# Counting two edge lists into one stored count block, in a four-layer graph network on one core

## The chip, the cores and the metric

The kernel runs on one core of a Trainium2 chip, as one program. The metric is the device time of one execution in microseconds (us). The kernel before has a median of 6248.3 us over three runs.

## What is computed

The reference is a graph network of four layers over 6250 nodes with 128 features and 106,250 directed edges (50,000 random pairs in both directions, and a loop at each node), sorted by destination. The change touches the third layer alone. Cut to what matters:

```python
h = x @ W_pre + b_pre
loop_mask = (src != dst).astype(h.dtype)[:, None]
for l in range(3):
    msgs = h[src] * loop_mask
    agg = jax.ops.segment_sum(msgs, dst, num_segments=N)
    x_neigh = agg @ W_conv[l] + b_conv[l]
    h = jnp.concatenate([x_neigh, h], axis=-1) @ W_upd[l] + b_upd[l]
    h = jax.nn.relu(h)
```

So each of three passes sums, for every node, the states of its neighbours. The same edges serve all three passes; only the state differs.

## The kernel before

**Blocks and counts.** The nodes are 49 blocks (BLKS) of 128. For a block of sources and a block of destinations a 128x128 matrix of counts says how many edges run from each source to each destination. The summed states of a block of destinations are then matmuls of the state with these matrices. Destinations are taken in groups of four blocks (SPAN), so that a matmul has 512 moving columns; there are 13 groups (GRPS), the last with one block only. The state is held as three bf16 terms that sum up to the f32 value (`terms`, in the fronts of slab_h, slab_a and slab_b), so each count matrix is multiplied three times.

**How counts are made.** The edges of a pair of blocks stand in a list of at most 128 edges, one per partition. Pairs of blocks that are equal or neighbours (NEAR: 0, 1, -1) may have more edges and have a second list. For one item VectorE compares a table of lane numbers with the numbers of an edge's source and destination and writes one-hot rows for four block pairs at once (line 1847, 128x1024 bf16, in a ring of three `spare` buffers). TensorE multiplies the one-hots of the sources with those of the destinations, one 128x128 matmul per block pair (line 1908, into bs_c). ScalarE evicts the 128x512 counts as bf16 into a ring in SBUF (line 1947, into `rings`).

**The items.** The work of a group is a row of items. Items 0 to 48 are the 49 source blocks (`pair_numbers`). Items 49, 50 and 51 are the second lists of the near pairs (`near_numbers`), one item for each member of NEAR: ITEMS is 52. An ordinary item is three adding matmuls of 512 columns (line 1892, into bs_a). A near item has another source block for each destination block, and so is 4 x 3 = 12 matmuls of 128 columns (line 1896).

**The passes.** In the first pass (`once` = 13 x 52 = 676 items) the counts are made, used and stored to the DRAM tensor `adjacency`. In the second and third pass they are loaded again. Stores and loads are chunks of KEEP = 4 items, issued by SyncE (lines 1986 and 1992) from and into a ring of AHEAD = 6 chunks. A load waits for the sums of the chunk that its place held six chunks before; the first loads wait for all stores.

**The order of the work.** `block_sums` writes out one loop over t by hand for each engine, with t counting items. PE counts item t and then adds up item t - 2. VectorE may make the one-hots of item t when the counts of item t - 3 are built. At fixed distances after the end of a group (`ended(t, after)`) come the group's evacuation (ScalarE, line 1955), the update with two f32 matmuls (lines 1920 and 1921), the Relu (line 1960), the transposes back (line 1931), and the split into terms (ScalarE lines 1966 and 1972, VectorE lines 1861 and 1868, at 16 and 20 items after the group's end). The stage before this one, `first_state`, makes the first state and writes the table of lane numbers (`lane2`) behind the last block of slab_b.

Of the kernel before, what the change touches and what calls it, by code (L numbers as in the profile page):

```python
# [20 lines left out]
BF16 = mybir.dt.bfloat16  # L21
# [6 lines left out]
P = 128  # L28
# [32 lines left out]
SPAN = 4  # L61
GRPS = -(-BLKS // SPAN)
NEAR = (0, 1, -1)
ITEMS = BLKS + len(NEAR)
KEEP = 4
AHEAD = 6
WINDOWS = 25 + len(NEAR)
PASSES = 3
NOBLOCK = 63 << 21
# [68 lines left out]
def gnn(nc, io, out):  # L138
    with ExitStack() as ctx:
# [8 lines left out]
        def sem(name):  # L148
            in_use.append(nc.alloc_semaphore(name=name))
            return in_use[-1]  # L150
# [1289 lines left out]
        def pair_numbers(g):  # L1440


            return late_bf[:, g * 2 * LATE:(g + 1) * 2 * LATE].rearrange("p (i e) -> p i e", e=8)

        def near_numbers(g):

            return late_bf[:, GRPS * 2 * LATE:].rearrange("p (g n e) -> p g n e", n=len(NEAR), e=8)[:, g]
# [257 lines left out]
        narrow = lambda g: P if g == GRPS - 1 else SPAN * P  # L1705
        state_t, agg_s = slab_acc[:, 0:BLKS * P], slab_acc[:, BLKS * P:BLKS * P + SPAN * P]
        remainder = slab_a[:, BLKS * P:BLKS * P + SPAN * P]
        lane2 = slab_b[:, BLKS * P:BLKS * P + P].bitcast(BF16).rearrange("p (l e) -> p l e", e=2)

        def terms(parity):  # L1710

# [98 lines left out]
        def block_sums():  # L1810
# [1 line left out]

            hot_ready, built, counted, summed = (sem(f"bs_{n}") for n in ("hot", "built", "counted", "summed"))
            taken, updated, relued, back = (sem(f"bs_{n}") for n in ("taken", "updated", "relued", "back"))
            high, left, middle, low = (sem(f"bs_{n}") for n in ("high", "left", "middle", "low"))
            stored, loaded = ([sem(f"bs_{n}{r}") for r in range(AHEAD)] for n in ("stored", "loaded"))
# [1 line left out]
            chunks = once // KEEP  # L1820
            LAG = 2
            span = lambda g: slice(g * SPAN * P, g * SPAN * P + narrow(g))
            hot = [a[:, :].bitcast(BF16).rearrange("p (x l e) -> p x l e", x=4, e=2) for a in spare]
            lanes = lane2.unsqueeze(1).to_broadcast([P, 4, P, 2])
            kept = rings[:, 0:AHEAD * KEEP * SPAN * P // 2].bitcast(BF16).rearrange("p (r f) -> p r f", f=SPAN * P)

# [5 lines left out]
            with ExitStack() as local, nc.Block() as block:  # L1832
# [5 lines left out]
                def _(dve):  # L1838
                    def body(dve):
                        for t in range(PASSES * once + 30):  # L1840
                            if t < once:
                                g, i = divmod(t, ITEMS)
                                if t >= 3:
                                    dve.wait_ge(built, t - 2)
                                numbers = pair_numbers(g)[:, i, :] if i < BLKS else near_numbers(g)[:, i - BLKS, :]
                                numbers = numbers.rearrange("p (x e) -> p x e", e=2).unsqueeze(2)
                                dve.tensor_tensor(hot[t % 3], lanes, numbers.to_broadcast([P, 4, P, 2]),  # L1847
                                                  ALU.is_equal).then_inc(hot_ready, 1)
                            q = ended(t, 16)
                            if q is not None:  # L1850
# [23 lines left out]
                def _(pe):  # L1874
                    def body(pe):
                        def add_up(t):
                            q, i = divmod(t, ITEMS)
                            n, g = divmod(q, GRPS)
                            w = narrow(g)
                            if n == 0:  # L1880
                                pe.wait_ge(counted, t + 1)
                            else:
                                chunk = t // KEEP - chunks
                                pe.wait_ge(loaded[chunk % AHEAD], 16 * (chunk // AHEAD + 1))
                                if g == 0 and i < BLKS and i % SPAN == 0:
                                    pe.wait_ge(low, (n - 1) * GRPS + i // SPAN + 1)
                            if i == 0 and q >= 2:
                                pe.wait_ge(taken, q - 1)
                            counts = kept[:, t % (AHEAD * KEEP), :]
                            for k, part in enumerate(terms(n % 2)):  # L1890
                                if i < BLKS:
                                    last = pe.matmul(ap[q % 2][:, 0:w], part[:, i * P:(i + 1) * P], counts[:, 0:w],  # L1892
                                                     start=(i == 0 and k == 0), stop=False)
                                for u in range(w // P if i >= BLKS else 0):
                                    b = min(max(0, g * SPAN + u + NEAR[i - BLKS]), BLKS - 1)
                                    last = pe.matmul(ap[q % 2][:, u * P:(u + 1) * P], part[:, b * P:(b + 1) * P],
                                                     counts[:, u * P:(u + 1) * P], start=False,
                                                     stop=(i == ITEMS - 1 and k == 2 and u == w // P - 1))
                            last.then_inc(summed, 1)

                        for t in range(PASSES * once + 30):
                            if t < once:
                                g = t // ITEMS
                                pe.wait_ge(hot_ready, t + 1)
                                if t >= 2:
                                    pe.wait_ge(counted, t - 1)
                                for u in range(narrow(g) // P):
                                    last = pe.matmul(cp[t % 2][:, u * P:(u + 1) * P], hot[t % 3][:, u // 2, :, u % 2],  # L1908
                                                     hot[t % 3][:, 2 + u // 2, :, u % 2], start=True, stop=True)
                                last.then_inc(built, 1)  # L1910
                            if LAG <= t < PASSES * once + LAG:
                                add_up(t - LAG)
# [469 lines left out]
```

## Time and profile before

| | us |
|---|---|
| median of three runs (lowest, highest) | 6248.3 (6248.07, 6255.58) |
| the profiled execution, its own time | 6244.44 |
| its span in the profile | 6241.4 |
| TensorE busy in the span | 4684.1 |
| VectorE busy | 3888.5 |
| ScalarE busy | 2901.7 |
| the stage of the change, from its first one-hots to its last adding matmul | 3304.3 to some 4814 |

Busy times are of the whole span, over stages with different limits, so they don't say what bounds the touched stage. A matmul's shown duration is longer than the time to the next matmul's start, since matmuls are pipelined: read the spacing of the starts. "PEld" is TensorE's weight load.

### The profile page before, as it was taken

How to read it: one execution, taken by the hardware profiler on the slowest of the kernel's cores; microseconds unless marked ns; L12 is line 12 of the kernel's file. 1: busy time of each engine (PE TensorE's matmuls, PEld its weight loads, DVE VectorE, ACT ScalarE, POOL GpSimd, SP SyncE). 2: the span in 40 equal slices, each digit the busy share in tenths (PEclk: the TensorE clock that was granted, in tenths of full speed). 3: DMA queues.
4: the chain of work that ended last, by engine and by line, in shares of the span. 5: the costliest groups of instructions: out<-in, count | busy, mean ns of one | idle time of the engine just before them, and what ended most of it. 6: DMA issues, size and time to landing. Idle time of an engine off the chain costs nothing. (4 is left out here: it accounts for less than half of the span.)

```text
span 6241.4 us, 131196 instructions
## 1 busy us (share of the span) xinstructions
PE 4684.1 (75%) x34493; PEld 3765.7 (60%) x34494; DVE 3888.5 (62%) x12908; ACT 2901.7 (46%) x6046; POOL 3083.4 (49%) x3290
## 2 busy tenths in 40 slices
PE   0003777777772787777739999999998599999997
PEld 0002677777762777777725665445444488888886
DVE  8884666666657776777777777100000588888887
ACT  4001444444441444444426666000000499999997
POOL 3660777777764677777700000000000178888885
PEclk9998999999995899999969999999999799999998
DMA  1001222222242122222202333556555244444444
GB/s 36 1 2 44 53 54 54 54 54 54 54 44 52 44 53 53 53 53 53 53 5 114 143 143 152 203 191 207 199 191 171 80 143 140 139 139 140 138 138 118
DMA packets 347635, 594.93 MB, mean 95 GB/s; under 512 B 76767, under 2 KB 222128, under 8 KB 347216
## 3 DMA queue, kind: packets, MB, share of 16 engines
q1 hardware_dynamic: 237024, 348.44, 16.5%
q0 software_dynamic: 110192, 242.20, 16.0%
q14 instruction: 314, 2.57, 0.1%
q8 instruction: 105, 1.72, 0.1%
HBM read 483.72 MB, written 107.48 MB: 95 GB/s over the span
## 5 line engine op out<-in xcount | busy, mean ns | idle before, releaser
L1317 POOL DMA_INDIRECT rings<-tab,stage_idx x1840 | 1787.9, 972 | 583.2 <-issue 559.3
L1288 POOL DMA_INDIRECT rings<-tab,stage_idx x880 | 912.7, 1037 | 238.5 <-issue 199.8
L1278 POOL COPY stage_idx<-dst_idx 128x4 int32 (+1 forms) x220 | 87.8, 399 | 1793.9 <-POOLq L2188 1792.6
L1616 ACT ACTIVATE slab_b<-a_x 128x512 f32<-128x512 f32 x460 | 274.7, 597 | 1356.5 <-PE a_x L1584 1342.3
L1582 PE MATMUL a_x<-quarter,rings 128*128 128x128 f32 x3680 | 858.5, 317 | 0.0
L1523 DVE SCALAR_TENSOR_TENSOR slab_acc<-slab_acc,slab_b,a_o 128x129 f32 x1840 | 637.9, 347 | 346.9 <-PE a_o L1602 263.2
L1581 PE MATMUL a_x<-far_bf,slab_b 128*128 128x128 bf16 x1840 | 417.3, 227 | 546.8 <-DVE slab_b L1509 287.7
L1584 PE MATMUL a_x<-own,quarter 128*128 x3680 | 754.1, 289 | 0.0
L1892 PE MATMUL bs_a<-rings,slab_h 128*128 128x512 bf16 (+1 forms) x1911 | 701.5, 369 | 12.5 <-DMA rings<-adjacency 12.5
L1892 PE MATMUL bs_a<-rings,slab_b 128*128 128x512 bf16 (+1 forms) x1911 | 701.9, 369 | 0.0
L1892 PE MATMUL bs_a<-rings,slab_a 128*128 128x512 bf16 (+1 forms) x1911 | 701.7, 369 | 0.0
L1582 PEld LDWEIGHTS a_x<-quarter,rings 128*128 128x128 f32 x3680 | 594.9, 203 | 25.8
L1584 PEld LDWEIGHTS a_x<-own,quarter 128*128 128x128 f32 x3680 | 596.8, 204 | 0.0
L1625 ACT ACTIVATE slab_b<-slab_b 128x128 f32<-128x128 f32 x1840 | 582.9, 390 | 14.9 <-DVE slab_b L1557 14.7
L1581 PEld LDWEIGHTS a_x<-far_bf,slab_b 128*128 128x128 bf16 x1840 | 189.1, 103 | 616.9 <-issue 491.8
L1847 DVE TENSOR_TENSOR spare<-slab_b,late 128x1024 bf16<-128x1024 bf16 x676 | 455.7, 691 | 119.9 <-PE bs_c L1908 117.8
L2131 PE MATMUL g_z<-w_edge,slab_h 128*128 128x256 f32 x1760 | 527.1, 381 | 0.0
L1602 PE MATMUL a_o<-rings,slab_b 128*128 128x129 f32 x3680 | 498.2, 279 | 0.0
L1947 ACT ACTIVATE rings<-bs_c 128x512 bf16<-128x512 f32 (+1 forms) x676 | 387.0, 573 | 203.5 <-PE bs_c L1908 200.9
L1602 PEld LDWEIGHTS a_o<-rings,slab_b 128*128 128x128 f32 x3680 | 462.2, 197 | 0.0
L1542 DVE CUSTOM_DVE_ANT_0 slab_b<-a_x,slab_b 128x128 f32<-128x128 f32 x1840 | 424.4, 285 | 19.6 <-ACT slab_b L1616 15.3
L2134 PEld LDWEIGHTS g_z<-slab_a,slab_h 128*128 128x128 f32 x1760 | 335.2, 190 | 45.5
(426 smaller groups left out, 9740.8 us busy)
## 6 DMA issues: line engine op xcount, KB each, us to landing
rings<-adjacency SPq DMA_DIRECT2D x338, 512.0 KB
adjacency<-rings SPq DMA_DIRECT2D x169, 512.0 KB, 2.6
rings<-in_edge SPq DMA_DIRECT2D x880, 64.0 KB
rings<-tab,stage_idx POOLq DMA_INDIRECT x2720
tab<-rings SPq DMA_DIRECT2D x52, 131.0 KB, 2.2
tab<-rings SPq DMA_DIRECT2D x26, 256.0 KB, 2.1
grouped<-slab_acc POOLq DMA_INDIRECT x245, 2.1
out<-slab_x SPq DMA_DIRECT2D x1, 3072.0 KB
```

The source lines that it names most:

```text
L1288: pool.indirect_dma_start(out=place[:, before, k, :], out_offset=None, in_=table, in_offset=bass.IndirectOffsetOnAxis(ap=stage[:, before, ...
L1317: pool.indirect_dma_start(out=place[:, r, k, :], out_offset=None, in_=table, in_offset=bass.IndirectOffsetOnAxis(ap=stage_idx[:, half * AR ...
L1523: dve.scalar_tensor_tensor(acc, acc, decay[(rr - 4) % 5][:, k:k + 1], op[r][:, k, 0:D + 1], ALU.mult, ALU.add).then_inc(merged, 1)
L1542: last = dve.tensor_tensor_reduce(out=score[c][:, k, :], in0=xp[c][:, k, :], in1=score[c][:, k, :], scale=1.0, scalar=FLOOR, op0=ALU.add, ...
L1581: pe.matmul(xp[r][:, k, :], mask[r][:, k, :], far_bf[:], start=True, stop=False)
L1582: pe.matmul(xp[r][:, k, :], ring[:, rr, k, D + 1:D + 2].to_broadcast([P, P]), quarter[:], start=False, stop=False)
L1584: last = pe.matmul(xp[r][:, k, :], quarter[:], own[:, bass.ds(block_of[k], 1)].to_broadcast([P, P]), start=False, stop=True)
L1602: last = pe.matmul(op[c][:, k, 0:D + 1], prob_t[c][:, k, :], ring[:, (rr - 3) % ARING, k, 0:D + 1], start=True, stop=True)
L1625: act.activation(prob[c][:, k, :], score[c][:, k, :], ACT.Exp, bias=minus[c][:, k:k + 1], scale=1.0 - SLOPE)
L1847: dve.tensor_tensor(hot[t % 3], lanes, numbers.to_broadcast([P, 4, P, 2]), ALU.is_equal).then_inc(hot_ready, 1)
L1892: last = pe.matmul(ap[q % 2][:, 0:w], part[:, i * P:(i + 1) * P], counts[:, 0:w], start=(i == 0 and k == 0), stop=False)
L2131: pe.matmul(zp[c][:, k, :], edge_t[c][:, k, :], weights["edge"][:, :], start=True, stop=False)
```

## The change

The second lists of the near pairs are no longer items. Their one-hots are made three at a time, once a group, before item `first_near(g) - 3`, into the tails of slab_h, slab_b and slab_x (`hot_near`). The tails are written again only when the counts of the last near pair of the group before are built. Where item i and destination block u are near, PE's counting matmul of that pair is followed by a second one, which accumulates the second list's counts on the same 128 columns of PSUM. The stored count block then holds both lists. ITEMS is 49, an item is always three adding matmuls, and the first pass has 637 items. A chunk is 7 items and the ring holds 3 chunks. The table of lane numbers moves from the tail of slab_b to the first columns of the weight tile "l0", which is no longer needed by then.

```diff
-ITEMS = BLKS + len(NEAR)
-KEEP = 4
-AHEAD = 6
+ITEMS = BLKS
+KEEP = 7
+AHEAD = 3
...
-        lane2 = slab_b[:, BLKS * P:BLKS * P + P].bitcast(BF16).rearrange("p (l e) -> p l e", e=2)
+        lane2 = weights["l0"][:, 0:P].bitcast(BF16).rearrange("p (l e) -> p l e", e=2)
...
-            hot = [a[:, :].bitcast(BF16).rearrange("p (x l e) -> p x l e", x=4, e=2) for a in spare]
+            one_hots = lambda a: a.bitcast(BF16).rearrange("p (x l e) -> p x l e", x=4, e=2)
+            hot = [one_hots(a[:, :]) for a in spare]
+            hot_near = [one_hots(slab[:, BLKS * P:BLKS * P + SPAN * P]) for slab in (slab_h, slab_b, slab_x)]
+            first_near = lambda g: max(0, g * SPAN - 1)
+            last_near = lambda g: min(BLKS - 1, g * SPAN + SPAN)
...
                                 g, i = divmod(t, ITEMS)
+                                in_pairs = lambda a: a.rearrange("p (x e) -> p x e", e=2).unsqueeze(2).to_broadcast(
+                                    [P, 4, P, 2])
+                                if i == max(0, first_near(g) - 3):
+                                    if g:
+                                        dve.wait_ge(built, (g - 1) * ITEMS + last_near(g - 1) + 1)
+                                    for n in range(len(NEAR)):
+                                        dve.tensor_tensor(hot_near[n], lanes, in_pairs(near_numbers(g)[:, n, :]),
+                                                          ALU.is_equal).then_inc(near_ready, 1)
                                 if t >= 3:
                                     dve.wait_ge(built, t - 2)
-                                numbers = pair_numbers(g)[:, i, :] if i < BLKS else near_numbers(g)[:, i - BLKS, :]
-                                numbers = numbers.rearrange("p (x e) -> p x e", e=2).unsqueeze(2)
-                                dve.tensor_tensor(hot[t % 3], lanes, numbers.to_broadcast([P, 4, P, 2]),
+                                dve.tensor_tensor(hot[t % 3], lanes, in_pairs(pair_numbers(g)[:, i, :]),
                                                   ALU.is_equal).then_inc(hot_ready, 1)
...
-                                if g == 0 and i < BLKS and i % SPAN == 0:
+                                if g == 0 and i % SPAN == 0:
                                     pe.wait_ge(low, (n - 1) * GRPS + i // SPAN + 1)
...
                             for k, part in enumerate(terms(n % 2)):
-                                if i < BLKS:
-                                    last = pe.matmul(ap[q % 2][:, 0:w], part[:, i * P:(i + 1) * P], counts[:, 0:w],
-                                                     start=(i == 0 and k == 0), stop=False)
-                                for u in range(w // P if i >= BLKS else 0):
-                                    b = min(max(0, g * SPAN + u + NEAR[i - BLKS]), BLKS - 1)
-                                    last = pe.matmul(ap[q % 2][:, u * P:(u + 1) * P], part[:, b * P:(b + 1) * P],
-                                                     counts[:, u * P:(u + 1) * P], start=False,
-                                                     stop=(i == ITEMS - 1 and k == 2 and u == w // P - 1))
+                                last = pe.matmul(ap[q % 2][:, 0:w], part[:, i * P:(i + 1) * P], counts[:, 0:w],
+                                                 start=(i == 0 and k == 0), stop=(i == BLKS - 1 and k == 2))
                             last.then_inc(summed, 1)
...
                                 if t >= 2:
                                     pe.wait_ge(counted, t - 1)
+                                i = t % ITEMS
+                                if i == first_near(g):
+                                    pe.wait_ge(near_ready, (g + 1) * len(NEAR))
                                 for u in range(narrow(g) // P):
-                                    last = pe.matmul(cp[t % 2][:, u * P:(u + 1) * P], hot[t % 3][:, u // 2, :, u % 2],
-                                                     hot[t % 3][:, 2 + u // 2, :, u % 2], start=True, stop=True)
+                                    twice = i - (g * SPAN + u) in NEAR
+                                    to = cp[t % 2][:, u * P:(u + 1) * P]
+                                    last = pe.matmul(to, hot[t % 3][:, u // 2, :, u % 2],
+                                                     hot[t % 3][:, 2 + u // 2, :, u % 2], start=True, stop=not twice)
+                                    if twice:
+                                        second = hot_near[NEAR.index(i - (g * SPAN + u))]
+                                        last = pe.matmul(to, second[:, u // 2, :, u % 2],
+                                                         second[:, 2 + u // 2, :, u % 2], start=False, stop=True)
                                 last.then_inc(built, 1)
```

## Rows read from the trace of the kernel before

**Rows 1.** The span in 40 slices of 156 us: busy tenths and TensorE's granted clock.
```profile
PE   0003777777772787777739999999998599999997
PEclk9998999999995899999969999999999799999998
```

**Rows 2.** Busy time by stretch: from:to, us, busy (instructions), clock, DMA share, GB/s.
```profile
3300.00:3920.00 620.00, 604.24 (x4998) 368.82 (x4999) 472.43 (x705) 407.79 (x727) 0.00 (x0) 0.97 0.37 146
3920.00:4820.00 900.00, 887.33 (x4911) 444.30 (x4909) 26.33 (x41) 48.40 (x81) 0.00 (x0) 0.99 0.58 197
...
3350.00:3880.00 530.00, 528.46 (x4404) 323.26 (x4402) 402.70 (x596) 360.86 (x618) 0.00 (x0) 1.00 0.36 144
```

**Rows 3.** Timeline, PE, pass two, end of a wide group: start us, us, instruction.
```profile
3990.41 0.38 PE L1892 MATMUL bs_a<-rings,slab_b 128*128 128x512 bf16 x1
3990.63 0.39 PE L1896 MATMUL bs_a<-rings,slab_h 128*128 128x128 bf16 x4
...
3992.64 0.38 PE L1892 MATMUL bs_a<-rings,slab_h 128*128 128x512 bf16 x1
```

**Rows 4.** Line 1896: one of its three terms: count, ns min/median/max.
```profile
L1896 PE MATMUL bs_a<-rings,slab_h x441: 217/219/314, 3351.7 to 4813.1; 128*128 128x128 bf16 x147
```

**Rows 5.** Timeline, first pass, ordinary items, VectorE and PE.
```profile
3500.37 0.69 DVE L1847 TENSOR_TENSOR spare<-slab_b,late 128x1024 bf16<-128x1024 bf16 x1 [0.18 <-PE bs_c L1908]
...
3500.82 0.39 PE L1908 MATMUL bs_c<-spare 128*128 128x128 bf16 x4
...
3501.24 0.69 DVE L1847 TENSOR_TENSOR spare<-slab_b,late 128x1024 bf16<-128x1024 bf16 x1 [0.18 <-PE bs_c L1908]
...
3501.69 0.39 PE L1908 MATMUL bs_c<-spare 128*128 128x128 bf16 x4
```

**Rows 6.** Timeline, PE, first pass: the first and the one after the near items.
```profile
3351.68 0.39 PE L1896 MATMUL bs_a<-rings,slab_h 128*128 128x128 bf16 x4
...
3354.37 0.38 PE L1892 MATMUL bs_a<-rings,slab_h 128*128 128x512 bf16 x1
```

**Rows 7.** Timeline, last group of the first pass: VectorE, and PE's weight load.
```profile
3897.55 15.13 DVE L1847 TENSOR_TENSOR spare<-slab_b,late 128x1024 bf16<-128x1024 bf16 x25
...
3898.29 0.10 PEld L1908 LDWEIGHTS bs_c<-spare 128*128 128x128 bf16 x1 [0.26 <-DVE spare L1847]
```

**Rows 8.** Timeline, PE, last group of pass two.
```profile
4363.82 0.23 PE L1892 MATMUL bs_a<-rings,slab_h 128*128 128x128 bf16 x1 [0.42 <-DMA rings<-adjacency]
4363.89 0.22 PE L1892 MATMUL bs_a<-rings,slab_a 128*128 128x128 bf16 x1
...
4365.09 0.23 PE L1892 MATMUL bs_a<-rings,slab_h 128*128 128x128 bf16 x1 [0.42 <-DMA rings<-adjacency]
...
4367.65 0.39 PE L1892 MATMUL bs_a<-rings,slab_h 128*128 128x512 bf16 x1 [0.44 <-DMA rings<-adjacency]
```

**Rows 9.** VectorE's subtraction (timeline); PE's waits for one-hots, 3350 to 3880.
```profile
3415.43 0.69 DVE L1861 TENSOR_TENSOR slab_a<-bs_t,slab_h 128x512 f32<-128x512 f32 x1 [0.42 <-ACT slab_h L1966]
...
PEld bs_c L1908 <- DVE spare L1847: 6.9, 11, 0.6
```

**Rows 10.** Timeline, start of the stage.
```profile
3305.06 1.21 PE L1908 MATMUL bs_c<-spare 128*128 128x128 bf16 x8 [5.69 <-DVE spare L1847]
```

**Rows 11.** Timeline, SyncE's and PE's, from pass one to pass two.
```profile
3913.37 0.32 SPq L1986 DMA_DIRECT2D adjacency<-rings  x1
3916.03 9.20 SPq L1992 DMA_DIRECT2D rings<-adjacency  x7
...
3919.58 0.61 PE L1892 MATMUL bs_a<-rings,slab_h 128*128 128x512 bf16 x1 [5.60 <-DMA rings<-adjacency]
3919.99 0.63 PE L1892 MATMUL bs_a<-rings,slab_a 128*128 128x512 bf16 x1
...
3925.47 0.38 PE L1892 MATMUL bs_a<-rings,slab_b 128*128 128x512 bf16 x1
```

**Rows 12.** Busy time by stretch (columns of rows 2), around the end of pass one.
```profile
3897.00:3911.00 14.00, 14.00 (x94) 7.98 (x94) 14.00 (x25) 6.47 (x24) 0.00 (x0) 0.50 0.56 226
```

More of the change, by code:

```diff
@@ L1810, in block_sums @@
         def block_sums():
-            hot_ready, built, counted, summed = (sem(f"bs_{n}") for n in ("hot", "built", "counted", "summed"))
+            hot_ready, near_ready = sem("bs_hot"), sem("bs_near")
+            built, counted, summed = (sem(f"bs_{n}") for n in ("built", "counted", "summed"))
             taken, updated, relued, back = (sem(f"bs_{n}") for n in ("taken", "updated", "relued", "back"))
```

## The prediction

> **What bounds the kernel now.** I read the 40 slices first, to find the stage that the change touches. It runs from about 3304 to 4814 us, and TensorE is at nine tenths in nearly all of those slices at a high clock [rows 1]. Then I read the busy time by stretch. The first pass (3300 to 3920) has PE busy 604 of 620 us, VectorE 472 and ScalarE 408. Passes two and three (3920 to 4820) have PE busy 887 of 900 us, with the other two engines nearly idle and the DMA engines at a share of 0.58 [rows 2]. So PE's instruction stream is the time of this stage, and whatever leaves it should come off the end. Nothing outside the stage is touched. What is left is to price a matmul, and to find where PE is *not* the bound.
>
> In passes two and three one wide matmul (512 columns) starts each 0.217 us. The near items of one group are 36 matmuls of 128 columns between 3990.63 and 3992.64: 2.01 us, or 0.0558 us each [rows 3]. There are 3 x 441 of them in the stage, 441 to a pass [rows 4]: 36 in each of twelve wide groups and 9 in the last.
>
> In the first pass an ordinary item takes 0.87 us: four counting matmuls and three wide ones, 4 x 0.056 + 3 x 0.216 = 0.87. VectorE starts a one-hot each 0.87 us too, but each start follows an idle 0.18 us that the counting matmul ends, so VectorE follows PE [rows 5]. The near items run at the narrow price here as well: from 3351.68 to 3354.37 there are 36 adding and 12 counting matmuls, 2.69 / 48 = 0.056 us [rows 6].
>
> The last group (one block of destinations) is different. In the first pass VectorE makes 25 one-hots back to back in 15.13 us, 0.605 us each, and PE waits 0.26 us at each of them: VectorE is the bound [rows 7]. In passes two and three, PE waits there for loads: pieces of four items arrive each 1.27 us while PE needs 0.67 us for one [rows 8].
>
> **Part 1: near matmuls leave passes two and three.** Twelve groups x 2.01 us x two passes = 48.2 us off a PE that is busy throughout. In the last group the 9 matmuls go under loads that bound it: 0 there.
>
> **Part 2: near matmuls leave the first pass.** Twelve groups x 36 x 0.0558 = 24.1 us off. The counting of the near lists is not saved but moved: 12 second matmuls a group (11 in the first, 2 in the last) in place of 12. So 0, within 0.2 us. They now accumulate on the 128 columns that the matmul just before wrote. The adding matmuls of the last group do exactly this, and at the high clock they are 0.056 us apart as well [rows 8], so I price them the same. The 39 evictions that ScalarE loses save nothing, since it is idle a third of the pass. In the last group VectorE makes 49 + 3 one-hots as before it made 52: 0.
>
> **Part 3: the three near one-hots come as a burst.** VectorE must put three between two ordinary ones, and all that is queued behind them on it is the next one-hot and, twice a group, a subtraction. The triple buffer allows this much lead: a one-hot that starts at 3501.24 is for the third count after the one that began at 3500.82, at 3500.82 + 3 x 0.87 = 3503.44, with its weight load some 0.2 us earlier, at 3503.2. With the burst the sequence is back to back from the previous start: 3500.37 + 4 x 0.605 + 0.69 = 3503.48 [rows 5, 7]. So PE is held some 0.3 us. For eleven groups this is 3.3 us. Groups 5 and 6 have their burst at items 16 and 20, where VectorE also serves the last group's update; PE already waits some 0.6 us for a one-hot there once a group, 11 times in 530 us [rows 9]. I add 0.75 us for each of these two. In the last group VectorE is the bound in any case: 0. In the first group the burst stands before the very first one-hot, when PE has nothing else: 3 x 0.605 = 1.8 us, behind the 5.7 us it waits there now [rows 10]. Together 1.8 + 3.3 + 1.5 = 6.6 us. The ends are 0 and the whole burst at each of 13 groups, 13 x 1.82 = 23.6 us. I take the value worked out from the starts since all its members have rows.
>
> **Part 4: chunks of seven items, a ring of three.** Between pass one and pass two PE stands 5.60 us: the last store goes out at 3913.37, the first load at 3916.03, and PE starts at 3919.58 [rows 11]. Seven items take 7/4 x 1.27 = 2.2 us to move where four took 1.27 [rows 8], so the store and the first load are each 0.95 us longer: +1.9 us (ends 0 and 4). The clock is at its lower level on both sides of this gap already (1.2 GHz: 0.50 from 3897 to 3911 [rows 12], and starts 0.42 us apart after it [rows 11]), so a longer gap costs no more there. In steady running PE eats a chunk in 7 x 0.65 = 4.5 us, and two loads are in flight or landed behind it; a load alone takes 3.55 + 0.95 = 4.5 us (estimate from rows 11 and 8), half of the 9 us that it has. So 0. In the last group of passes two and three I followed the ring: a load goes out when the chunk three before is summed, and one lands each 2.2 us. The group and the first item of the next come out at about 15.9 us, against 4351.5 to 4367.65, some 16.1 us, before. I take 0 (ends: 1 us gained, 6 us lost, each pass). The smaller ring (21 items, not 24) and the shorter list (49, not 52) cancel.
>
> Moving the lane table costs the same copy. The change of register use and of the order of waits on SP is nothing that PE reads.
>
> **The sum.** -48.2 - 24.1 + 6.6 + 1.9 = -63.8 us, against the profiled run of 6244.44 us (span 6241.4). That run lies 3.9 us below the median of 6248.3; carried over to the median, 6248.3 - 64 = 6184 us.
>
> **Where a page prices it otherwise.** By the trace, 0.0558 us is the spacing of a narrow matmul with its own weight load [rows 3]. The Trainium skill (TensorE: Matmul & The Clock Gate, Back-to-back issue gap) has about 81 ns for such pairs in a real kernel and 131 ns at 512 columns. By it, parts 1 and 2 would give 36 x 36 x 0.081 = 105 us in place of 72. The trace disagrees on both widths (0.056 and 0.217 us), and it decides.
>
> **Rivals.** *A: the bursts cost their full length.* If VectorE's lead is already spent when a burst comes, PE stands 1.8 us thirteen times: 6248 - 64 + 17 = 6201. For it: the stall of 0.6 us per group shows that the lead can be spent [rows 9]. Against it: the 0.18 us of idle before every ordinary one-hot, which rebuilds it. 0.08.
>
> *B: the clock falls at the bursts.* If PE's gaps dropped the clock at each of eleven bursts, PE would run some 14 wide matmuls at 0.425 in place of 0.217 us as it does after the gap between the passes [rows 11], 2.9 us each, 32 us together: 6216. Against it: eleven stalls of 0.6 us stand in a stretch with a granted clock of 1.00 [rows 2, 9]. The same page of the Trainium skill (A second HAM failure mode: psum-queue depth-cycling) says that frequent small idles between groups of matmuls make the clock swing between its levels; this trace does not bear it out for gaps of this size. 0.04.
>
> *C: the passes are bound by loads after all.* Then only part 2 is gained: 6248 - 24 + 9 = 6233. Against it: a DMA share of 0.58, and no wait for a load inside the wide groups. 0.03.
>
> *D, slower: the one-hots lose their packed rate.* Every one of the 676 reads the lane table, which moves from slab_b to the tail of a weight tile, and 39 write to the tails of slabs. A subtraction of 512 f32 elements takes 0.69 us [rows 9], as a one-hot of 1024 bf16 does [rows 5], so unpacked elements cost twice as much: about 1.14 us a one-hot. VectorE would bound the first pass with 676 x 1.14 + 13 x 1.2 = 786 us in place of 608: +178 - 46 = +132, or 6380. It decides from about 0.95 us a one-hot, where 676 of them and the subtractions eat all that PE gives back. Against it: type, steps and width of the operands stay. 0.03.
>
> **How the numbers follow.** The forecast 0.82, A 0.08, B 0.04, C 0.03, D 0.03. The range reaches down to all costs at zero and 2 us gained in the last groups (-48.2 - 24.1 - 2 = -74: 6174, and 2 for scatter) and up past A with the ends of part 4 in it: 6172 to 6210. A measurement of this kernel can tell about 0.2% (12 us) from no change. All but D are faster by more than that; some doubt on what I don't see goes to "same". Faster 0.95, same 0.02, slower 0.03.
>
> **What the profile will show.** Right: the line of narrow adding matmuls is gone; the stretch from the first load to the end of pass three is 46 to 50 us shorter, the first pass 15 to 20 us; PE's waits for one-hots rise by 5 to 8 us, one short one per group; the gap between passes is about 7.5 us; one-hots stay at 0.605 us back to back. Wrong: one-hots above 0.87 us, a granted clock below 1 inside the wide groups of the first pass, waits for loads inside wide groups, or waits for one-hots above 20 us in sum over what they are.

## The result and the profile after

The changed kernel takes 6190.99 us (median of four runs, 6189.49 to 6191.38), the kernel before 6251.24 us beside it: a ratio of 0.9904, 95% interval 0.989 to 0.9917. That is 60 us faster. The prediction had 64 us (6248.3 to 6184, a ratio of 0.9898).

| | before | after |
|---|---|---|
| median, us | 6251.24 | 6190.99 |
| profiled execution, own time | 6244.44 | 6191.31 |
| its span | 6241.4 | 6189.6 |
| TensorE busy | 4684.1 | 4621.7 |
| stage, first one-hot to last adding matmul | 1508.9 | 1449.9 |

The two spans are only 52 us apart, and the two stages 59. The difference lies ahead of the stage: its first one-hot comes at 3310.4 instead of 3304.3, behind code that differs only in the place of the lane table. Over the fourteen profiles of this case the first count of this stage came between 3297.8 and 3312.9 us. This scatter is why the experiments are read from the stage inside one profile, and the medians only beside it.

The same stretches as in [rows 2] and [rows 12], in the changed kernel (from:to, us, then PE, PEld, DVE, ACT, POOL busy with instructions, granted clock, DMA share, GB/s):

```profile
3310.00:3900.00 590.00, 578.40 (x4553) 343.13 (x4553) 462.48 (x700) 384.73 (x686) 0.00 (x0) 0.98 0.35 142
3907.00:4761.00 854.00, 840.43 (x4025) 396.23 (x4026) 26.02 (x40) 48.04 (x80) 0.00 (x0) 0.99 0.57 195
3350.00:3860.00 510.00, 507.59 (x3999) 300.30 (x3997) 395.33 (x596) 341.36 (x585) 0.00 (x0) 1.00 0.34 140
```

PE is still busy throughout, with some 880 fewer matmuls in passes two and three. The clock is at 1.00 in the wide groups of the first pass, bursts or not.

The line that answers to [rows 4] is gone. In its place stands the second counting matmul, 49 + 48 + 48 = 145 of them, as worked out; and the timeline shows that a pair of counting matmuls on the same 128 columns starts 0.06 us apart:

```profile
L1922 PE MATMUL bs_c<-slab_h x49: 217/220/308, 3313.0 to 3897.7; 128*128 128x128 bf16 x49
L1922 PE MATMUL bs_c<-slab_x x48: 217/219/308, 3313.2 to 3897.1; 128*128 128x128 bf16 x48
L1922 PE MATMUL bs_c<-slab_b x48: 218/219/308, 3313.7 to 3865.0; 128*128 128x128 bf16 x48
```
```profile
3411.77 0.22 PE L1918 MATMUL bs_c<-spare 128*128 128x128 bf16 x1
3411.83 0.22 PE L1922 MATMUL bs_c<-slab_h 128*128 128x128 bf16 x1
3411.89 0.22 PE L1918 MATMUL bs_c<-spare 128*128 128x128 bf16 x1
3411.95 0.22 PE L1922 MATMUL bs_c<-slab_x 128*128 128x128 bf16 x1
```

A burst in an ordinary group, on VectorE's timeline and on that of PE's weight loads. It runs at 0.60 us a one-hot, and PE's next weight load has an idle time of 0.41 us before it. It starts 0.28 us later than the spacing of the ones before (3404.44, 3405.32) would have it. Its matmul starts only 0.07 us late, since it usually stands 0.2 us behind its weight load and here starts with it:

```profile
3403.33 0.69 DVE L1858 TENSOR_TENSOR spare<-w_l,late 128x1024 bf16<-128x1024 bf16 x1 [0.19 <-PE bs_c L1918]
3403.94 0.68 DVE L1854 TENSOR_TENSOR slab_h<-w_l,late 128x1024 bf16<-128x1024 bf16 x1
3404.54 0.69 DVE L1854 TENSOR_TENSOR slab_b<-w_l,late 128x1024 bf16<-128x1024 bf16 x1
3405.14 0.68 DVE L1854 TENSOR_TENSOR slab_x<-w_l,late 128x1024 bf16<-128x1024 bf16 x1
3405.74 3.69 DVE L1858 TENSOR_TENSOR spare<-w_l,late 128x1024 bf16<-128x1024 bf16 x6
```
```profile
3406.48 0.23 PEld L1918 LDWEIGHTS bs_c<-spare 128*128 128x128 bf16 x4 [0.41 <-DVE spare L1858]
```

The gap between the passes, which was 5.60 us in [rows 11]. SyncE's part and PE's part:

```profile
3898.34 0.32 SPq L2000 DMA_DIRECT2D adjacency<-rings  x1
```
```profile
3903.04 1.28 SPq L2006 DMA_DIRECT2D rings<-adjacency  x3
```
```profile
3907.66 0.61 PE L1902 MATMUL bs_a<-rings,slab_h 128*128 128x512 bf16 x1 [8.70 <-DMA rings<-adjacency]
```

The last store took 4.7 us to be done (two of the stores before it 3.5) where it took 2.66, and the first load landed after 4.6 us where it took 3.55.

The last group of pass two, to be held against [rows 8]. It begins at 4315.49 and ends with the start at 4335.79, 20.3 us; before it took 16.1:

```profile
4321.30 0.23 PE L1902 MATMUL bs_a<-rings,slab_h 128*128 128x128 bf16 x1 [0.77 <-DMA rings<-adjacency]
4323.49 0.23 PE L1902 MATMUL bs_a<-rings,slab_h 128*128 128x128 bf16 x1 [0.84 <-DMA rings<-adjacency]
4326.75 0.29 PE L1902 MATMUL bs_a<-rings,slab_h 128*128 128x128 bf16 x1 [1.91 <-DMA rings<-adjacency]
4331.24 0.23 PE L1902 MATMUL bs_a<-rings,slab_h 128*128 128x128 bf16 x1 [0.44 <-DMA rings<-adjacency]
4335.79 0.39 PE L1902 MATMUL bs_a<-rings,slab_h 128*128 128x512 bf16 x1 [3.20 <-DMA rings<-adjacency]
```

A chunk should have come each 2.2 us. It did once, at 4323.49; then it was 3.3 us, 4.5 for two, and 4.55 for the last. The clock has a part in the last one. The chunk begun at 4326.75 took PE 2.1 us, the ones at 4321.30 and 4323.49 took 1.1 (the granted clock was 0.52 from 4327 to 4330, and 1.00 from 4321 to 4324). The load that waits for its sums went out at 4329.20, and the last piece came only at 4335.79.

### The profile page after: what moved, and what is told of

The parts are those of the page before. It is cut to its first block and busy times, and to the rows that moved or that the text cites. A ratio compares the mean times of both kernels' runs of the same rounds, so it can differ in the third digit from the quotient of the medians.

```text
span 6189.6 us, 128187 instructions
## 1 busy us (share of the span) xinstructions
PE 4621.7 (75%) x33168; PEld 3703.9 (60%) x33169; DVE 3880.4 (63%) x12908; ACT 2880.2 (47%) x6007; POOL 3082.4 (50%) x3290
## 5 line engine op out<-in xcount | busy, mean ns | idle before, releaser
L1858 DVE TENSOR_TENSOR spare<-w_l,late 128x1024 bf16<-128x1024 bf16 x637 | 425.7, 689 | 107.7 <-PE bs_c L1918 95.6
L1961 ACT ACTIVATE rings<-bs_c 128x512 bf16<-128x512 f32 (+1 forms) x637 | 364.7, 573 | 204.6 <-PE bs_c L1918 185.9
```

What stands on the lines that cost most here:

```text
L1858: dve.tensor_tensor(hot[t % 3], lanes, in_pairs(pair_numbers(g)[:, i, :]), ALU.is_equal).then_inc(hot_ready, 1)
```

## The experiments

All of them are read in the same way. From each profile's timeline I took the stage apart: the first pass from its first counting matmul to its last adding one, the gap to the first adding matmul of pass two, the wide groups of passes two and three, and their last groups (from the last wide matmul before to the next wide one, or to the end). Where the record of a pass's first matmul is missing in the trace (e1 to e8), the start of its weight load, 0.4 us ahead of the first matmul shown, is taken. In kernels that keep the near adding matmuls, those of the group before fall into the last column, 2.0 us a pass, and 44.2 us into the column of wide groups.

```
us              first pass    gap  wide groups 2+3  last groups 2+3   stage
before              608.61   5.91           856.62            36.97  1508.1
after               585.72   9.01           814.06            38.54  1447.3
e1 old ring         585.74   7.77           811.08            31.95  1436.5
e2 before, ring     608.46   7.81           856.36            50.22  1522.9
e3 near out 2+3     608.56   5.80           815.46            32.68  1462.5
e5 near out 1       595.72   6.16           855.41            37.06  1494.4
e4 spread           585.09   8.08           814.00            39.20  1446.4
e6 burst once       581.85   9.27           812.24            36.69  1440.1
e7 early loads      585.52   7.70           811.23            38.54  1443.0
e8 tight            585.67   6.82           813.17            26.01  1431.7
e9 short            576.09   9.91           813.31            40.54  1439.9
e10 loads first     585.96   0.31           810.31            36.15  1432.7
e11 small chunks    586.07   6.81           813.74            33.85  1440.5
e12 together        576.14   1.72           810.05            25.82  1413.7
```

The six kernels with the ring and last groups of the changed kernel (after, e4, e6, e7, e9, e10) show how far a column is to be trusted: their last groups take 36.2 to 40.5 us together, and their wide groups 810.3 to 814.1. Most of the scatter of the wide groups is the clock. After the gap between the passes PE's starts are at the low spacing for 3.3 to 6.2 us (e10 and e12, with hardly a gap, apart). After the last group of pass two they are at it in six of the fourteen profiles, the changed kernel's among them, and at the high one in the rest.

Each kernel has one profile, and the ratios of the runs bear the stages out only in part. For e2 both say 15 us slower. For the eleven others the ratio gives 5 to 14 us less off the kernel before than the stage does, and for e1, e5, e6 and e11 the stage's figure lies just outside the interval. Beside the experiments the kernel before was timed but not profiled, and the changed kernel was not timed, so why the two differ stays open. A difference between two rows of the table is one profile against one.

My theory, M, was that of the prediction: PE's stream is the time, a narrow matmul is worth 0.056 us of it, and what the changed kernel missed of 64 us went to the larger chunks.

**What is a near adding matmul worth?** Two kernels from the kernel before. `n` is the pass; e5 has `if not n and not (...)` in place of the condition:

```diff
                                 for u in range(w // P if i >= BLKS else 0):
+                                    if n and not (k == 2 and u == w // P - 1):
+                                        continue
                                     b = min(max(0, g * SPAN + u + NEAR[i - BLKS]), BLKS - 1)
```

e3, left out in passes two and three:

> The kernel before without the near adding matmuls in passes two and three (11 of 12 in each near item are left out, so the second lists are missing from these sums). Theory M (a narrow matmul is worth 0.0558 us on a stream that is bound by PE): 33 x 24 x 0.0558 = 44.2 us faster, the stretch from the first load to the last sum from 893.6 to about 849.5, ratio 0.9929. Rival C (loads bound the passes): clearly less, waits for loads inside wide groups.

e5, left out in the first pass:

> The kernel before without the near adding matmuls in the first pass alone (11 of 12 per near item left out; the near items still have their one-hots, counts and eviction). Theory M with PE as the bound throughout: 33 x 12 x 0.0558 = 22.1 us faster. But a near item then is four counting matmuls and one adding one, 0.28 us of PE, against 0.605 us of VectorE for its one-hot: if VectorE takes over in these three items, the lead of three items is spent and PE waits some 1 us per group, so only 10 to 14 us come off. I expect the second, about 12 us, ratio 0.998.

Measured: e3 takes 45.6 us off the stage (ratio 0.9942, 0.9926 to 0.9959, some 36 us), against 44.2 expected; rival C falls. e5 takes 12.9 us off the first pass and 13.8 off the stage, where 10 to 14 were expected (but by the ratio only 0 to 12: 0.9991, 0.9981 to 1.0), so VectorE does take over when the near items keep their one-hots and lose their sums. In the wide groups of e5's first pass PE waits for one-hots twice as often as in [rows 9]:

```profile
PEld bs_c L1910 <- DVE spare L1847: 13.2, 22, 0.6
PE bs_c L1910 <- DVE spare L1847: 4.7, 11, 0.4
```

This says something about the change: it gets the full 2 us per group in the first pass because it also moves the one-hots away from three items with little matmul work.

**What does the new ring cost?** e1 gives the changed kernel the old ring, e2 the kernel before the new one. A pass doesn't divide into these chunks, so both pad it:

```diff
-            chunks = once // KEEP
+            chunks = -(-once // KEEP)
+            place_of = lambda t: t // once * chunks * KEEP + t % once
+            done_by = lambda c: c // chunks * once + min(once, (c % chunks + 1) * KEEP)
...
-                            sp.wait_ge(summed, (c + chunks - AHEAD + 1) * KEEP)
+                            sp.wait_ge(summed, done_by(c + chunks - AHEAD))
```

> The changed kernel with the old ring (chunks of 4 items, 6 of them; a pass is padded to 640 item places, so its last chunk holds one item). Theory M (what the changed kernel fell short of -64 us went to the larger chunks): the gap between pass one and two falls from 8.7 us back to 5.6 or less (the last store has one item's work behind it), the last groups of passes two and three from 20.4 and 17.9 us to about 15.5 each, so 7 to 10 us under the changed kernel, a ratio to the kernel before of 0.9888 or so. Rival (the loss lies in the bursts of one-hots or in longer sums): within 2 us of the changed kernel, 0.9904.

> The kernel before with the new ring alone (chunks of 7 items, 3 of them, a pass padded to 679 item places). Theory M: the gap between the passes grows by 3 us, the last groups by 1 to 4 us each: 6 to 9 us slower than before, ratio 1.001 to 1.0015. Rival: no difference. In the wide groups both say that no load is waited for.

e1: stage 10.8 us shorter than the changed kernel's, 6.6 of it in the last groups, 3.0 in the wide groups (within their scatter), 1.2 in the gap (ratio to before 0.9902, 0.9886 to 0.9919: on the medians alone it could not be told from the changed kernel). e2: 14.7 us longer, more than expected, 13.3 of it in the last groups and 1.9 in the gap, and slower on the medians too (1.0024, 1.0014 to 1.0034). So the ring costs 8 to 15 us (8 is e1 without its wide groups), most of it in the last groups, 7 and 13 us. With the old ring, chunks of four arrive each 1.27 us here as they did before:

```profile
4311.15 0.23 PE L1904 MATMUL bs_a<-rings,slab_h 128*128 128x128 bf16 x1 [0.42 <-DMA rings<-adjacency]
4312.42 0.23 PE L1904 MATMUL bs_a<-rings,slab_h 128*128 128x128 bf16 x1 [0.42 <-DMA rings<-adjacency]
4313.70 0.23 PE L1904 MATMUL bs_a<-rings,slab_h 128*128 128x128 bf16 x1 [0.44 <-DMA rings<-adjacency]
```

The stretches show why: with the old ring (first fence, e1) the DMA engines are full, with the new one (second fence, changed kernel) they are not all the time, and the clock falls. Over the whole last group they moved 304 GB/s (4315.49 to 4335.79), and 375 in e1 (4304 to 4318).

```profile
4305.00:4310.00 5.00, 2.57 (x38) 2.05 (x39) 0.18 (x1) 0.00 (x0) 0.00 (x0) 1.00 1.01 368
4310.00:4315.00 5.00, 2.76 (x39) 2.12 (x40) 0.00 (x0) 0.28 (x1) 0.00 (x0) 1.00 1.02 406
```
```profile
4325.00:4330.00 5.00, 3.25 (x31) 3.07 (x32) 0.00 (x0) 0.00 (x0) 0.00 (x0) 0.66 0.90 346
4330.00:4335.00 5.00, 2.15 (x36) 1.80 (x33) 0.00 (x0) 0.28 (x1) 0.00 (x0) 1.00 0.90 268
4335.00:4340.00 5.00, 4.21 (x12) 1.56 (x13) 0.00 (x0) 0.00 (x0) 0.00 (x0) 0.67 0.75 300
```

e11 keeps the room of 21 items and cuts it into seven chunks of three (KEEP = 3, AHEAD = 7, padded as above):

> The changed kernel with its 21 item places cut into 7 chunks of 3 items instead of 3 chunks of 7 (padded to 639 item places). Theory: the last groups of passes two and three lose by the size of the piece that must be summed before the next load goes out, so that only two loads are in flight and the DMA engines fall to a share of 0.90; then small chunks bring what the old ring of 6 x 4 brought: last groups from 20.5 and 18.0 us to 17.4 and 14.6 or less, the stage 9 to 12 us shorter. Rival (the loss is the smaller room, 21 instead of 24 items): 3 to 5 us.

It lies between the two: the stage is 6.9 us shorter, 4.7 in the last groups and 2.2 in the gap (0.991, 0.9893 to 0.9926). By these single profiles the cut is worth more than half of the ring's cost and the room the rest; with a scatter of 2 us either way in the last groups I don't split it more finely.

**What does a burst cost?** e4 spreads it, e6 leaves it out after the first group:

```diff
-                                if i == max(0, first_near(g) - 3):
+                                for n in range(len(NEAR)):
+                                    if i == max(0, first_near(g) - 6 + 2 * n):
...
```
```diff
-                                if i == max(0, first_near(g) - 3):
+                                if i == 0 and g == 0:
```

> The changed kernel with the three near one-hots of a group made at three places, two items apart, instead of in one burst (in the first group they stay together). Theory M (a burst holds PE 0.2 to 0.3 us in an ordinary group and 0.7 to 1.2 in groups 5 and 6): PE's waits for one-hots in the wide groups fall by 2 to 4 us, the time by as much. Rival A (the bursts cost their full 1.8 us): 15 to 20 us faster.

> The changed kernel with near one-hots in the first group alone; the later groups count with those of the first (their second lists are left out). It takes 36 of the 39 near one-hots off VectorE. Theory M: 2 to 4 us off in the wide groups, and 3 x 0.605 = 1.8 us in the last group, which VectorE bounds: 4 to 6 us together. Rival A: 20 us.

e6's first pass is 3.9 us shorter: 2.1 in the wide groups and 1.8 in the last, which is 3 x 0.605. e4 gets 0.6 us of it where 2 to 4 were expected: spreading the three hardly helps. Rival A falls.

Where the 2.1 us are can be read item by item, since ScalarE evicts the counts of each item once. Held against e6, the changed kernel loses 0.1 us at each burst in groups 1, 2 and 8 to 11, nothing in 3 and 4, 0.4 in groups 5 and 6 each, and 1.0 in group 7. So three groups take 1.8 of the 2.1 us. In group 7 the burst comes three one-hots after VectorE's second operation for the last group's update, with the lead not built up again:

```profile
3653.31 0.69 DVE L1879 TENSOR_TENSOR slab_b<-slab_a 128x512 bf16<-128x512 f32 x1 [1.32 <-ACT slab_a L1986]
3653.92 1.89 DVE L1858 TENSOR_TENSOR spare<-w_l,late 128x1024 bf16<-128x1024 bf16 x3
3655.73 0.68 DVE L1854 TENSOR_TENSOR slab_h<-w_l,late 128x1024 bf16<-128x1024 bf16 x1
```
```profile
3658.27 0.40 PE L1918 MATMUL bs_c<-spare 128*128 128x128 bf16 x4 [0.81 <-DVE spare L1858]
```

The ratios (e4 0.9911, 0.9895 to 0.9928; e6 0.9913, 0.9897 to 0.993) don't tell such small parts.

**What is in the gap between the passes?** e7 relaxes the wait of the first loads. e10 also puts two of them ahead of the last store in SyncE's program:

```diff
                             if c < AHEAD:
-                                for r in range(AHEAD):
-                                    sp.wait_ge(stored[r], 16 * len(range(r, chunks, AHEAD)))
+                                r = (c + chunks) % AHEAD
+                                sp.wait_ge(stored[r], 16 * len(range(r, chunks, AHEAD)))
```
```diff
+                        for c in range(chunks - 1):
+                            store(c)
+                        for c in range(AHEAD - 1):
+                            load(c)
+                        store(chunks - 1)
+                        for c in range(AHEAD - 1, (PASSES - 1) * chunks):
+                            load(c)
```

> The changed kernel, where each of the first three loads waits for the stores of its own place of the ring only, not for all stores. Theory M (the gap of 8.7 us between pass one and two is the last store, 4.7 us, and then the first load, 4.6 us): the first load goes out some 8 us before the end of the pass and is there in time, the gap falls to 0 to 2 us; 7 to 9 us faster. The clock: PE starts the pass at its lower level all the same.

> As the run with early loads, but SyncE issues the first two loads ahead of the last store. Theory M, mended (in the run with early loads SyncE still had the first load behind the last store in its program, and PE waited while that store and three loads shared the DMA engines at a share of 1.0): the first load now goes out a dozen items before the pass ends and is there in time; the gap falls from 9.0 us to 0 to 2.5 us, the stage by 6.5 to 9 us. Rival (the gap is the price of the first load from DRAM whenever it is issued): still 7 to 8 us.

e7 missed: the gap fell by 1.3 us only. The ratio is that of the changed kernel (0.9904, 0.9887 to 0.992). The loads could not pass the last store in SyncE's own order. Two went out at 3887.78 and 3889.43, right behind it (issued at 3887.34), and the third at 3891.87, when it was done. The DMA engines were busy all the way until PE's first weight load at 3895.34, nearly full at the end:

```profile
3892.00:3894.00 2.00, 0.00 (x0) 0.00 (x0) 0.00 (x0) 0.00 (x0) 0.00 (x0) 0.50 0.97 391
3894.00:3896.00 2.00, 0.25 (x1) 0.28 (x3) 0.00 (x0) 0.00 (x0) 0.00 (x0) 0.50 1.01 419
```

From the first load's issue to its landing they moved 355 GB/s, 2.7 MB, where a chunk has 0.9. So in this version the gap is mostly bytes moved ahead of or beside the first chunk, not a wait on a semaphore. e10 bears that out. Its first load goes out at 3885.56 and the gap is gone: 0.31 us from start to start. And PE comes back to the high clock 0.7 us after its first wide matmul, where the changed kernel runs at the low one for 5.9 us:

```profile
3891.55 0.31 PE L1902 MATMUL bs_a<-rings,slab_b 128*128 128x128 bf16 x1
3891.86 0.61 PE L1902 MATMUL bs_a<-rings,slab_h 128*128 128x512 bf16 x1
3892.26 0.49 PE L1902 MATMUL bs_a<-rings,slab_a 128*128 128x512 bf16 x1
3892.58 0.38 PE L1902 MATMUL bs_a<-rings,slab_b 128*128 128x512 bf16 x1
3892.80 0.38 PE L1902 MATMUL bs_a<-rings,slab_h 128*128 128x512 bf16 x1
```

The stage is 14.6 us shorter (0.9893, 0.9877 to 0.991): 8.7 from the gap, 3.8 from the wide groups and 2.4 from the last groups. The last two are within their scatter: e7, with a gap of 7.7 us, has 2.8 of the 3.8 us as well, since PE's clock came back earlier there than in the changed kernel and was not lost behind the last group of pass two. That the missing gap itself is worth more than about 1 us of clock is not shown.

**What bounds the last group?** e8 moves only the used columns of its chunks, e9 makes only the used one-hots:

```diff
+            tight = lambda c: c % chunks >= (GRPS - 1) * ITEMS // KEEP
+
+            def kept_at(t):
+                at, w = t % (AHEAD * KEEP) * SPAN * P, SPAN * P
+                if tight(t // KEEP):
+                    at, w = t // KEEP % AHEAD * KEEP * SPAN * P + t % KEEP * P, P
+                return kept_all[:, at:at + w]
```
```diff
+                                xs = slice(0, 4, 2 if g == GRPS - 1 else 1)
...
-                                dve.tensor_tensor(hot[t % 3], lanes, in_pairs(pair_numbers(g)[:, i, :]),
+                                dve.tensor_tensor(hot[t % 3][:, xs, :, :], lanes, in_pairs(pair_numbers(g)[:, i, :]),
```

> The changed kernel, where the chunks of the last group (12 per cent of a pass's items but only 128 of 512 columns used) are stored and loaded without the unused columns, a quarter of the bytes. Theory M: the last groups of passes two and three are bound by PE again, 49 x 0.168 us and the update, 12 to 13 us instead of 20.4 and 17.9; the gap falls by the shorter last store, 2 us: 13 to 15 us faster. Rival (the last groups wait for latency or for the update chain, not for bytes): under 5 us.

> The changed kernel, where VectorE makes only the two of four pairs of one-hot rows that the last group (one block of destinations) uses. Theory M (VectorE bounds the last group of the first pass, 52 one-hots x 0.605 us = 31.5 of its 31.8 us, which is why nothing of the near items came off there): a one-hot takes about 0.34 us, the group 17 to 20 us, 12 to 14 us faster. Rival (PE at its lower clock takes over: 4 matmuls x 0.104 and a handshake, 0.5 us an item): 5 us faster.

e8: 15.7 us off the stage, 12.5 in the last groups, 2.2 in the gap (0.9887, 0.987 to 0.9903), so these groups waited for bytes. e9: the last group of the first pass falls from 31.8 to 21.8 us, 10 us where 12 to 14 were expected (0.9902, 0.9886 to 0.9919). Of the 10 us the stage keeps 7.5, the gap and the last groups being longer in this profile by 0.9 and 2.0, within their scatter. In the group's second half VectorE is still the bound, at 0.335 us a one-hot, as 21 of them back to back show. In its first ten us (the first of the two stretches below) VectorE is busy for 6.6 us only and waits for PE's counts, while PE also does the f32 matmuls of the last group's update; so the group is longer than 52 one-hots. The clock stays at 1.00, where the changed kernel has 0.50 in the second half of this group:

```profile
3867.75 7.12 DVE L1861 TENSOR_TENSOR spare<-w_l,late 128x512 bf16<-128x512 bf16 x21
```
```profile
3855.00:3865.00 10.00, 8.72 (x79) 5.49 (x77) 6.64 (x18) 5.98 (x21) 0.00 (x0) 1.00 0.54 220
3865.00:3875.00 10.00, 8.85 (x104) 6.21 (x105) 9.52 (x28) 7.29 (x27) 0.00 (x0) 1.00 0.77 313
```

e12 has e8, e9 and the order of e10:

> The changed kernel with the three things together: the last group's chunks stored and loaded without unused columns, its short one-hots, and the first two loads ahead of the last store. By theory M the parts add up, since they lie in different stretches: 14 to 16 us (last groups and last store) + 12 to 14 + 6 to 8 less 2 that the store is counted twice: stage 30 to 36 us shorter than the changed kernel's 1447, ratio to the kernel before about 0.985. Rival (one limit takes over from another, as the first load from the last store): 20 us.

The stage takes 1413.7 us, 33.6 less than in the changed kernel: 9.6 in the first pass, 7.3 in the gap, 4.0 in the wide groups and 12.7 in the last groups. The parts add up nearly: by themselves e8, e9 and e10 gave 15.7 + 7.5 + 14.6 = 37.8, and 30 to 36 were expected. The median is 6152.47 us (6140.38 to 6154.1), a ratio of 0.9859 to the kernel before, interval 0.9843 to 0.9875. It leaves nothing of the computation out and is faster than both kernels; the changed kernel's own interval begins at 0.989.

## Why the prediction came out

By its own steps, in us of the stage from the first one-hot on (-59.0 measured, -63.8 forecast):

**Part 1, near matmuls out of passes two and three, -48.2.** Right. In the wide groups the column falls by 42.6. The near items of 22 groups in it are 44.2, less 1.6 that pass three gives back to the clock (0.67 in the stretch from 4335, above). e3 shows the same by itself.

**Part 2, near matmuls out of the first pass, -24.1, and part 3, bursts, +6.6.** The forecast for both is -17.5, the profile has -22.9 from the first count on and +1.8 ahead of it, -21.1. The mechanism was right, the bursts were priced too high. In the wide groups they cost 2.1 us (e6) where I had 3.3 + 1.5: 0.1 for an ordinary burst in place of 0.3, because I took the weight load's delay for that of its matmul. The two that meet the update cost 0.4 each where I had 0.3 + 0.75, and a third one, in group 7, costs 1.0, which I had not seen. The 1.8 in the first group came as worked out. (-24.1 + 2.1 is 0.9 short of the -22.9. The rest lies in the first group, which fell from 47.4 to 43.9 us, 1.5 more than its near matmuls. PE runs there at the low spacing for 6.0 us before and 3.75 after. In the four kernels with the old near items this is 5.1 to 6.0 us, in the ten others 3.7 to 4.2. Why it differs is open.) In the last group the 49 + 3 one-hots cost what 52 did: 31.8 us with the burst, 30.0 without it.

**Part 4, the ring, +1.9.** This is the term that was mis-sized. The gap cost 3.1 in place of 1.9: besides the longer transfers, the last store took 1 us more than its bytes explain (two earlier ones of the same size took 3.5). And "in the last group I followed the ring ... I take 0" was wrong. The two last groups went from 33.0 (37.0 less the near items in that column) to 38.5, +5.6. The hand count let one chunk land each 2.2 us; the trace has 3.3 and 4.5 us between some. With three chunks a load goes out only when seven items are summed, two are in flight at most, and the engines fall to a share of 0.90; PE's low clock at one chunk held the last load back for another us. "The smaller ring and the shorter list cancel" failed by the size of the first: in the last groups alone it is 6.6 us by e1 and 13.3 by e2. That the shorter list gave the rest back is argued, not shown. The end that I had kept for it, 6 us a pass, did hold it.

So 2.7 too much for the bursts, 0.9 more at the start of the pass, 6.8 too little for the ring, and 1.6 for the clock in pass three that I had not priced, make -63.8 into some -59. That the sum came within 5 us is in part luck: the errors had both signs. And what the profile was to show came only in part. The waits for one-hots rose as said (PE's weight loads, 3350 to 3860: from 6.9 to 12.3 us, 22 in place of 11). But the first pass fell by 21 us in place of 15 to 20, the stretch from the first load to the end of pass three by 40 in place of 46 to 50, and the gap was 8.7 us in place of 7.5.

**The rivals.** A (full bursts) is refuted by e6, C (loads bound the wide groups) by e3. B (the clock falls at the bursts) did not come in the first pass, where the clock is 1.00 from 3350 to 3860; it did come at another place, the waits of the last group. That PE's short waits in the last group of pass two, 0.4 to 3.2 us, go with a clock of 0.66 is in the stretches above. The Trainium skill tells of a kernel where frequent small idle times of PE between groups of matmuls made the clock swing between its levels (TensorE: Matmul & The Clock Gate, A second HAM failure mode: psum-queue depth-cycling). There PE cycled through PSUM banks and here it waits for loads; with that difference it fits this place, and not the bursts. D (one-hots lose their rate) did not come: 0.605 us back to back, as before.

## What to carry to other kernels

Removing matmuls pays their full spacing only where PE's stream is the bound; find the stretches where it isn't (a narrow last group, the seam between two passes) and read there how the other terms change. A ring's total size is not enough: seven chunks of three in the same room gave back 6.9 us. Ask how much must be consumed before the next transfer may go out, and try it on the shortest consumer, not on the steady state. A tail group that is padded to full width pays for it in every resource, here some 15 us of loads and stores and 10 us of one-hots.

## What the runs showed of the hardware

The order in a queue's program can hold a transfer as firmly as a semaphore: e7, which relaxed the wait alone, gained 1.3 us of the gap, e10 all but 0.3. In e7 the first of three loads, issued 0.44 us behind a store of the same size, landed 7.6 us after its issue, against 4.6 us where three loads went out with the store already done (the changed kernel); the DMA engines moved 391 to 419 GB/s when they were full. PE rose to 2.4 GHz 0.7 us after the first wide matmul when no gap stood before it (e10, one profile). In the twelve profiles where PE stood idle for 5.5 to 9.7 us it took 3.3 to 6.2 us, and a longer idle time did not mean a later rise: 5.9 us after 5.6 idle (the kernel before), 4.6 us after 9.7 idle (e9). In e12, where the clock was at 1.00 ahead of an idle time of 1.5 us, it did not fall.
